# Third up product ahead of the output projection, one rounding moved to GpSimd, and a reordered final part in a two-layer attention and expert kernel

**Profiler page.** The page is one execution under the profiler, slowest core; times in us unless marked ns, Lnnn a source line. Parts: engine busy times, 40 slices in busy tenths (PEclk is TensorE's granted clock), DMA queues, the critical chain, the costliest instruction groups (busy, mean ns, idle before and its releaser), DMA issues.

```text
span 714.9 us, 20994 instructions
## 1 busy us (share of the span) xinstructions
PE 565.4 (79%) x7021; PEld 378.3 (53%) x7083; DVE 587.9 (82%) x1563; ACT 478.4 (67%) x1179; POOL 401.7 (56%) x625
## 2 busy tenths in 40 slices
PE   1799999998999899887317999999999986788431
PEld 0366666666666566665104666666666663344210
DVE  4688899998899989987455988888888889997596
ACT  0377777776677666765127999999999983376263
POOL 3124544554688758777862544445555553776581
PEclk9999999999999999999557999999999997568755
DMA  9999999990000000000032333333333321222031
GB/s 209 353 296 285 280 289 289 288 264 3 14 25 25 17 10 22 25 21 28 30 111 66 103 112 114 116 109 120 116 119 115 112 73 53 51 51 53 25 104 48
DMA packets 126505, 81.25 MB, mean 114 GB/s; under 512 B 10937, under 2 KB 117313, under 8 KB 126401
## 3 DMA queue, kind: packets, MB, share of 16 engines
q1 hardware_dynamic: 121264, 70.89, 33.1%
q0 software_dynamic: 5136, 9.02, 4.7%
HBM read 18.85 MB, written 49.55 MB: 96 GB/s over the span
## 4 chain that ended last, share of the span: by engine, by line
PE 29%; DVE 27%; ACT 19%; issue 16%; POOL 6%; DMA 2%; SPq 1%; DVEq 0%; ACTq 0%; POOLq 0%
PE m_ps L1079 4%; ACT rot L728 4%; DVE mneg L1192 4%; ACT pexp L730 3%; ACT vd L730 3%; POOL experts_sb L564 2%; PE p_ps L1033 2%; POOL xbuf L501 2%; PE e_ps L1091 2%; ACT vd L652 2%; DVE early L1299 2%; DVE rot L1317 2%; DVE rot L1314 2%; PE p_ps L1056 2%; PE e_ps L888 2%
## 5 line engine op out<-in xcount | busy, mean ns | idle before, releaser
L611 ACT ACTIVATE pexp<-e_ps 128x512 f32<-128x512 f32 x128 | 73.2, 600 | 33.6 <-PE e_ps L907 31.2
L1192 DVE TENSOR_REDUCE mneg<-m_ps 128x4 bf16<-128x512 f32 x128 | 84.7, 683 | 13.2 <-PE m_ps L874 12.7
L564 POOL DMA_INDIRECT experts_sb<-ybuf,slots x64 | 64.1, 1002 | 28.3 <-issue 19.0
L1079 PE MATMUL m_ps<-xs,wb 128*128 128x512 f16 x276 | 75.1, 382 | 2.4 <-ACT pexp L730 1.2
L501 POOL DMA_INDIRECT xbuf<-x,slots x64 | 65.8, 1028 | 16.1 <-issue 11.1
L1042 PE MATMUL yq_ps<-kv,tri_sb 128*128 128x360 f32 x128 | 51.1, 527 | 4.4 <-DVE pr L1472 3.9
L888 PE MATMUL e_ps<-early 128*128 128x256 bf16 x256 | 49.9, 275 | 3.2 <-DVE early L1364 3.2
L924 PE MATMUL yq_ps<-pexp,vd 128*32 128x128 f32 x512 | 49.0, 282 | 0.1
L558 POOL TENSOR_TENSOR pexp<-rot,pexp 128x512 f16<-128x512 f32 x24 | 27.3, 1159 | 38.7 <-DVE kv L1447 26.3
L509 POOL COPY xn_all<-early 128x128 f32<-128x128 f32 x32 | 13.0, 407 | 61.3 <-DVE early L1283 57.4
L1473 DVE TENSOR_REDUCE yts<-pr 128x144 f32<-128x720 f32 x32 | 44.9, 1402 | 1.1
(11 more groups left out here) (221 smaller groups left out, 1935.7 us busy)
## 6 DMA issues: line engine op xcount, KB each, us to landing
xbuf<-zero_sb SPq DMA_DIRECT2D x71, 256.0 KB, 4.2
ybuf<-zero_sb SPq DMA_DIRECT2D x71, 256.0 KB, 4.0
wb<-experts_sb SPq DMA_DIRECT2D x46, 256.0 KB, 2.3
xs<-xbuf SPq DMA_DIRECT2D x23, 256.0 KB, 2.7
ybuf<-vd SPq DMA_DIRECT2D x23, 256.0 KB, 2.2
experts_sb<-in_experts_w SPq DMA_DIRECT2D x8, 512.0 KB, 6.7
x_all<-in_x SPq DMA_DIRECT2D x8, 256.0 KB, 5.3
xbuf<-x,slots POOLq DMA_INDIRECT x64
```

Source lines behind the costliest of these rows:

```text
L564: nc.gpsimd.indirect_dma_start(yg[:, n, k, b * C:b * C + C], None, ybuf, bass.IndirectOffsetOnAxis(ap=slots[:, k, B * n + b:B * n + b + 1] ...
L611: nc.scalar.activation(pexp[:, j, :, :], e_ps[j % 2][:, :, :], ACT.Exp, scale=float(D) ** -0.5).then_inc(exp_ready.sem, 1)
L1079: last = nc.tensor.matmul(u_ps[f % 2], wb1[:, i % 2, f, a, :], xg16[:, i % 2, b, :], start=k == 0, stop=k == len(PARTS) - 1)
L1192: nc.vector.tensor_reduce(mneg[:, n.batch, j // 2, (j % 2) * NG:(j % 2) * NG + NG], m_ps[j % 2][:, :, :], AX.X, ALU.max, negate=True).then ...
```

**Old kernel.**

| what | us |
|---|---|
| median of three runs | 719.72 |
| the profiled execution: its own time | 716.83 |
| its span in the profile | 714.9 |
| busy: TensorE / VectorE / ScalarE / GpSimd | 565.4 / 587.9 / 478.4 / 401.7 |
| 470 to 520 us (loop), busy of 50: TensorE / VectorE / ScalarE / GpSimd | 44.75 / 41.24 / 46.71 / 25.12 |
| 680 to 715 us (end), busy of 35: the same | 9.01 / 26.95 / 18.53 / 17.44 |
| one gather on GpSimd, from start to start, 600 to 660 us | 1.25 |
| GpSimd's idle time ahead of the first deviation, to 668.10 us | 8.45 |
| one tanh of the final part | 0.63 |
| one addition of rows with its statistics in the final part | 0.70 + 0.87 + 0.36 |

**Task.**

```python
xn = layernorm(x)
s = L1_attn(xn)              # Chebyshev features, prefix sums, then out @ W_out.T
# gate:
out = 0
for e in range(8):           # cw: softmax weights of the two chosen experts, else 0
    y = gelu(xn @ w1[e].T + b1[e])       # 128 -> 512, exact GELU
    y = y @ w2[e].T + b2[e]              # 512 -> 128
    out = out + y * cw[e]
g = silu(layernorm(out + xn) * ln_w + ln_b)
x = x + s * g
```

**Modification.** In the loop TensorE runs the third up product ahead of the output projection. For the third block of hidden units (`ROUNDED = 2`) ScalarE writes the 32-bit GELU only, and GpSimd rounds it before it subtracts. In the final part SiLU on ScalarE takes the place of tanh and one vector pass (the factor 0.5 in the copy of the projection goes with it); `gate` is cut into `affine` and `gate`; the deviations come in five rounds, with the last gathers between them; the calls on ScalarE and VectorE have a new order.

```diff
+ROUNDED = 2
-ROUNDS = [(0, 5), (5, 6), (6, 7), (7, 8)]
+ROUNDS = [(0, 3), (3, 5), (5, 6), (6, 7), (7, 8)]
+def gelus_done(i, f=0):
+    return 7 * i + 2 * f - (f > ROUNDED)
...
 # GpSimd, low_parts
                 for f in range(FB):
-                    pool.wait_ge(s_gelu, 2 * (FB * i + f) + 2)
+                    pool.wait_ge(s_gelu, gelus_done(i, f + 1))
                     after(pool, s_pass_done, i - 1)
+                    if f == ROUNDED:
+                        nc.gpsimd.tensor_copy(hid[i % 2][:, 0, f, :], gel[f]).then_inc(s_high, 1)
+                        pool.wait_ge(s_high, i + 1)
                     nc.gpsimd.tensor_tensor(hid[i % 2][:, 1, f, :], gel[f], hid[i % 2][:, 0, f, :], ALU.subtract).then_inc(s_low, 1)
...
             for n in range(6):
                 gather(n)
+            gather(6, (0,))
             deviation(0)
-            gather(6)
+            gather(6, (1,))
             deviation(1)
-            gather(7)
+            gather(7, (0,))
             deviation(2)
+            gather(7, (1,))
             deviation(3)
+            deviation(4)
...
 # ScalarE
-                nc.scalar.mul(s1_all[:, chebyshev_tile(c), :], o_ps, 0.5).then_inc(s_s1_copied, 1)
+                nc.scalar.copy(s1_all[:, chebyshev_tile(c), :], o_ps).then_inc(s_s1_copied, 1)
...
                 nc.scalar.activation(gel[f], u_ps[f % 2], ACT.Gelu, bias=b1b[:, i % 2, f:f + 1]).then_inc(s_gelu, 1)
+                if f == ROUNDED:
+                    return
                 after(act, s_pass_done, i - 1)
                 nc.scalar.activation(hid[i % 2][:, 0, f, :], u_ps[f % 2], ACT.Gelu, bias=b1b[:, i % 2, f:f + 1]).then_inc(s_gelu, 1)
...
-            def tangent(n):
-                act.wait_ge(s_gate, GATE * n + 2)
-                nc.scalar.activation(e2[n % 2], y2[n % 2], ACT.Tanh, scale=0.5).then_inc(s_tanh, 1)
+            def silu(n):
+                act.wait_ge(s_affine, 2 * n + 2)
+                after(act, s_result, n - 1)
+                nc.scalar.activation(e2[n % 2], y2[n % 2], ACT.Silu).then_inc(s_silu, 1)
...
             normalise(0)
             normalise(1)
-            tangent(0)
-            tangent(1)
+            silu(0)
             normalise(2)
+            silu(1)
+            weigh_rows(6)
             normalise(3)
-            tangent(2)
-            weigh_rows(6)
-            tangent(3)
+            silu(2)
             normalise(4)
-            tangent(4)
-            normalise(5)
+            silu(3)
             weigh_rows(7)
-            tangent(5)
-            normalise(6)
-            tangent(6)
-            normalise(7)
-            tangent(7)
+            for n in range(5, TAUS):
+                normalise(n)
+                silu(n - 1)
+            silu(TAUS - 1)
...
 # TensorE, the loop
                 down(i, 0)
+                up(i + 1, 2)
                 if c:
                     project_out(c - 1)
-                up(i + 1, 2)
                 down(i, 1)
...
 # VectorE
+            def affine(n):
+                y = y2[n % 2]
+                dve.wait_ge(s_normed, B * (n + 1))
+                nc.vector.tensor_tensor(y, y, lnw_sb[:, :].unsqueeze(1).to_broadcast([P, B, C]), ALU.mult).then_inc(s_affine, 1)
+                dve.wait_ge(s_affine, 2 * n + 1)
+                nc.vector.tensor_tensor(y, y, lnb_sb[:, :].unsqueeze(1).to_broadcast([P, B, C]), ALU.add).then_inc(s_affine, 1)
+
             def gate(n):
-                ...
+                r = res[n % 2]
                 tiles = slice(B * n, B * n + B)
+                dve.wait_ge(s_silu, n + 1)
                 after(dve, s_out[n % 2], 16 * (n // 2))
+                nc.vector.tensor_tensor(r, e2[n % 2], s1_all[:, tiles, :], ALU.mult).then_inc(s_gate, 1)
+                dve.wait_ge(s_gate, n + 1)
                 nc.vector.tensor_tensor(r, r, x_all[:, tiles, :], ALU.add).then_inc(s_result, 1)
...
-            for n in range(5):
+            for n in range(4):
                 spread(n)
             centre(0)
+            spread(4)
+            affine(0)
+            affine(1)
             gate(0)
+            centre(1)
+            affine(2)
+            gate(1)
+            affine(3)
+            gate(2)
             spread(5)
-            gate(1)
-            gate(2)
-            centre(1)
+            affine(4)
             gate(3)
+            spread(6)
+            centre(2)
             gate(4)
-            spread(6)
+            affine(5)
+            spread(7)
+            centre(3)
             gate(5)
-            centre(2)
-            spread(7)
+            affine(6)
+            centre(4)
             gate(6)
-            centre(3)
+            affine(7)
             gate(7)
```

More of the change, by code:

```diff
@@ L378, in program @@
         s_gelu = sem("s_gelu")
+        s_high = sem("s_high")
         s_rows_copied = sem("s_rows_copied")
@@ L383, in program @@
         s_cw_copied = sem("s_cw_copied")
-        s_tanh = sem("s_tanh")
+        s_silu = sem("s_silu")
+        s_affine = sem("s_affine")
         s_keys = sem("s_keys")
@@ L431, in load_up @@
             def load_up(i):
-                after(sp, s_gelu, 2 * FB * (i - 1))
+                after(sp, s_gelu, gelus_done(i - 1))
                 expert = sp.value_load(owner[0:1, 0, i:i + 1], min_val=0, max_val=E - 1)
@@ L555, in low_parts, with gather @@
                 for f in range(FB):
-                    pool.wait_ge(s_gelu, 2 * (FB * i + f) + 2)
+                    pool.wait_ge(s_gelu, gelus_done(i, f + 1))
                     after(pool, s_pass_done, i - 1)
+                    if f == ROUNDED:
+                        nc.gpsimd.tensor_copy(hid[i % 2][:, 0, f, :], gel[f]).then_inc(s_high, 1)
+                        pool.wait_ge(s_high, i + 1)
                     nc.gpsimd.tensor_tensor(hid[i % 2][:, 1, f, :], gel[f], hid[i % 2][:, 0, f, :], ALU.subtract).then_inc(s_low, 1)
-            def gather(n):
-                for k in range(2):
+            def gather(n, parts=(0, 1)):
+                for k in parts:
                     for b in range(B):
@@ L763, in normalise @@
                 act.wait_ge(s_shift2, round_of(n))
-                after(act, s_result, n - 1)
+                after(act, s_silu, n - 1)
                 for b in range(B):
@@ L1074, in up @@
                 g = FB * i + f
-                after(pe, s_gelu, 2 * (g - 1))
+                after(pe, s_gelu, gelus_done(*divmod(g - 1, FB)) if g else 0)
                 pe.wait_ge(s_rows_copied, i + 1)
@@ L1142, in _ @@
                 if c == NT - 5:
-                    pe.wait_ge(s_gelu, 2 * FB * PASSES)
+                    pe.wait_ge(s_gelu, gelus_done(PASSES))
                     pe.wait_ge(s_y_copied, PASSES)
@@ L1514, in centre @@
                 nc.vector.scalar_tensor_tensor(shift2[:, tiles], mv2[:, tiles, 0], -1.0, rstd2[:, 1, tiles], ALU.mult, ALU.mult).then_inc(s_shift2, 1)
-            def gate(n):
[L1518 to L1525, removed]
+            def affine(n):
[4 more added lines that the diff above has]
+                nc.vector.tensor_tensor(y, y, lnb_sb[:, :].unsqueeze(1).to_broadcast([P, B, C]), ALU.add).then_inc(s_affine, 1)
@@ L1526, in gate @@
+            def gate(n):
+                r = res[n % 2]
                 tiles = slice(B * n, B * n + B)
-                dve.wait_ge(s_normed, B * (n + 1))
-                done(nc.vector.tensor_tensor(y, y, lnw_sb[:, :].unsqueeze(1).to_broadcast([P, B, C]), ALU.mult))
-                done(nc.vector.tensor_tensor(y, y, lnb_sb[:, :].unsqueeze(1).to_broadcast([P, B, C]), ALU.add))
+                dve.wait_ge(s_silu, n + 1)
                 after(dve, s_out[n % 2], 16 * (n // 2))
-                done(nc.vector.tensor_tensor(r, y, s1_all[:, tiles, :], ALU.mult))
@@ L1532, in gate @@
-                dve.wait_ge(s_tanh, n + 1)
-                done(nc.vector.scalar_tensor_tensor(r, e, 1.0, r, ALU.add, ALU.mult))
+                nc.vector.tensor_tensor(r, e2[n % 2], s1_all[:, tiles, :], ALU.mult).then_inc(s_gate, 1)
+                dve.wait_ge(s_gate, n + 1)
                 nc.vector.tensor_tensor(r, r, x_all[:, tiles, :], ALU.add).then_inc(s_result, 1)
-                assert at[0] == GATE * (n + 1)
             dve.wait_ge(s_s1_copied, NT)
-            for n in range(5):
+            for n in range(4):
```

**Predicted.** The prediction took the loop's 9.10 us pass to be bound by a chain of waits alternating between TensorE and ScalarE. Sum: 719.7 - 14.3 (loop) + 2 (final part) = 707.4 us; range 700.5 to 712.5.

**Effect.** New time over old: 0.9892, so faster.

The changed kernel takes 710.16 us (median of four runs, 708.96 to 711.53), the kernel before 719.11 us in the same comparison. The ratio is 0.9892, with a 95% interval of 0.9864 to 0.9919: about 8 us, or 1.1%, faster. The two medians alone lie 8.95 us apart, which is inside that interval (5.8 to 9.8 us).

A forecast was written before the change was run, and what follows sets the result against it.

The forecast's parts named there:

- The up product inside the wait: Expert loop, TensorE: the third up product, moved ahead, runs inside the 0.88 us wait at the output projection, its input buffer free.
- 22 x 0.65 = 14.3 us: Expert loop: the chain loses the third up product's 0.65 us in each of 22 passes, saving 14.3 us.
- The GELU that ScalarE drops: Expert loop, ScalarE: saves nothing more, since the fourth GELU then waits for the fourth up product, which the chain sets.
- The rounding on GpSimd: Expert loop: takes about 1.1 us, priced like GpSimd's subtraction of the same size, and fits with about 1 us to spare.
- The way to slower: Expert loop: rounding takes 3.5 us, GpSimd sharing access with VectorE; passes wait (9.5 us), about 730 us; chance of slower 0.03.
- The final part: After the loop: last weighting ends about 5 us earlier, but 20 us follow instead of 12.9; gives back about 2 us.
- GpSimd's idle 8.45 us: Final part: four gathers fill this idle time, and the last weighting ends about 5 us earlier than 699.4.
- The mechanism named: Final part: fifth SiLU stands behind last weighting and sixth normalisation, VectorE's gate ahead of last addition; 20 us then follow.

**Why the prediction was right in direction and too large.**

The kernel was forecast at 707.4 us and measured 710.16 us, within the stated range of 700.5 to 712.5 and faster as forecast. The gain was forecast as 12.3 us and is about 8 us. That the time lies in the range is in part luck: with the 7.9 us that the loop gained in place of the 14.3 forecast, the forecast's own sum gives 713.8 us. Two smaller things brought it down: the final part cost 0.3 us in place of 2, and the kernel before has a median of 718.05 us over 13 runs, where the sum started from 719.7.

The main cause of the measured gain is one swap on TensorE: with the third up product ahead of the output projection, and nothing else changed, the kernel took 0.9903 of its time before, where the whole change took 0.9892. With everything but that swap it took 1.0005 (0.999 to 1.002).

**The up product inside the wait: right.** The forecast read from the chain that TensorE stood 0.88 us at the output projection, for ScalarE's copy of the transposed tile, and that the up product fits there. It does: the wait is 0.22 us now, and the product's 0.65 us have left the chain.

**22 x 0.65 = 14.3 us: the step that failed.** Over 22 passes the loop became 7.9 us shorter. The forecast took 0.65 us out and let all that follows move up unchanged. The attention projection could not: it waits for ScalarE's copy of the projected tile out of the same bank of PSUM (the memory that TensorE writes to), and that copy stands behind a copy of the expert rows that takes 1.05 us. Before, the up product ran in between, and the copy was long over when the projection's turn came; with the product gone the projection started 0.25 us after the copy's end, and cost the chain 1.00 us where it had cost 0.70. So 0.30 of the 0.65 us came back. With the copy of the projected tile moved ahead of the copy of the rows, the projection fell to 0.77 us, a pass to 8.52 us, and the 22 passes to 12.3 us less than before: most of what was missing. The row to read was one that is not on the chain, that copy in the kernel before:

```profile
502.47 0.33 ACT L717 ACTIVATE xn1t_all<-p_ps 128x128 f32<-128x128 f32 x1
...
503.40 0.86 PE L1033 MATMUL p_ps<-w_in,xn1t_all 128*128 128x384 f32 x2
```

It ended 0.60 us ahead of the projection (502.80 and 503.40 us). Less the 0.25 us that pass between the copy's end and the projection's start where it waits, the projection had 0.35 us to move up, and 0.345 us is what a pass became shorter.

The Trainium skill, in the section "PSUM bank collisions raise a hardware error" of "PSUM — Partial Sum Buffer", says that two engines must be kept apart by semaphores on a bank's quadrant and not merely on an address. This kernel keeps the projection's 384 columns and the projected tile's 128 columns in one bank and waits accordingly. The trace shows the cost of that wait (0.30 us a pass); no run here shows what happens without it.

**The GELU that ScalarE drops: right, it saves nothing.** With the rounding on GpSimd and the old order on TensorE a pass took 9.10 us as before; with the new order it took 8.767 us with both GELUs on ScalarE and 8.755 us without the dropped one. In the changed kernel ScalarE's busy time in 130 us of the loop fell from 120.27 to 115.77 us, and it waits instead.

**The rounding on GpSimd: it fits, and its price was too high.** It was priced at 1.1 us like the subtraction, with 1 us to spare. It takes 0.61 us and leaves 1.57 us. The way to slower, a rounding of 3.5 us that holds up each down product, was not seen. The reason named for it, that GpSimd shares its access with VectorE, may show in the last subtraction of a pass: 1.29 us, where in the kernel before it took 1.16. But it took 1.26 us with the swap alone too, where nothing is rounded on GpSimd.

**The final part: both halves right, their sum a little off.** The forecast had the last weighting 5 us earlier and 20 us in line behind it where 12.9 had been, +2 us in all. From the first gather, the weighting ended 5.65 us earlier and 18.8 us followed, +0.3 us. GpSimd's idle 8.45 us ahead of the first deviation are gone, as forecast, and 2.97 us stand ahead of the third round. The mechanism named, the fifth SiLU behind the last weighting with VectorE's gate ahead of the last addition, is shown: with that SiLU and the normalisation ahead of it moved before the weighting, VectorE's idle time there fell from 7.85 to 2.23 us, the last addition started 3.0 us earlier, and the kernel took 706.45 us, where the changed kernel took 710.16. A term was left out: SiLU makes ScalarE load a table, 1.28 us between the second normalisation and the first SiLU, where the tanh followed the GELUs with none in the final part. It is on the chain that ended last, and inside the 5.65 us. It did not delay the SiLU by all of the 1.28 us: VectorE worked on that SiLU's input until 663.37 us, so the SiLU at 664.15 us was held up by 0.8 us at most. The Trainium skill gives about 1283 ns for a load and 1380 ns for a drain (section "What ACT_TABLE_LOAD costs" of "ScalarE: Activation LUTs"); the load agrees with the trace, and the drain is not in it: the SiLU starts at 664.15 us, 0.02 us after the load ends.

**What stays open.** What the new final part costs depends on the execution. The old one took 113.6 us from the first gather in the kernel before, and 111.3 us with the swap alone. In the stretch from 30 to 50 us behind the first gather the granted TensorE clock was 0.74 in the former and 0.91 in the latter, and GpSimd waited 8.45 and 6.51 us for the first statistics. The new one took 113.8 to 113.9 us at 0.91 (old order on TensorE), at 0.83 (changed kernel) and at 0.74 (copy of the projected tile first). So beside an old final part at the same clock it is 0.3 us longer at 0.74, and 2.4 us longer at 0.91. The chains fit that: in the changed kernel the chain runs through GpSimd's gathers from the first one on, in the kernel before through the last steps of the attention, on VectorE and TensorE, up to 668.10 us. But these are single executions, and that the clock makes the difference is not shown. The timed runs with all but the swap (0.999 to 1.002) speak for less than 1.5 us.

**What to carry to other kernels.**

An instruction that leaves the chain was also the cover of waits that end behind it: before a term is credited, see for each instruction that moves up how long ago its own inputs and buffers were ready, and credit no more than the smallest of these slacks. On an engine that runs in order, place a short copy that frees a shared bank ahead of a long one that nobody waits for yet. And when a function is replaced by one that is shorter in operations, count what stands in line behind the last arrival, and whether the function needs a table that the old one had loaded.

**What the runs showed of the hardware.**

GpSimd rounds 128 x 512 values from 32 to 16 bits in 0.61 us, about half of its subtraction of the same size (1.16 to 1.29 us), whose other input is in 16 bits. A 128x128 multiplication on VectorE took 291 ns on average in the changed kernel, and 833 ns where it ran beside GpSimd's subtractions, with ScalarE's copy of the projected tile moved first. TensorE's granted clock stayed at 1.00 (the upper level, 2.4 GHz) from 430 to 560 us, at 117.75 us busy of 130 as at 126.66. In the last 34 us of the changed kernel, where TensorE was busy for 7.49 us, it was 0.50 (the lower level, 1.2 GHz). From 30 to 50 us behind the first gather it was between 0.74 and 0.91 from execution to execution.
